# Four-layer graph network on one core: the Pool queue stores the attention rows that it gathered, two groups behind, and the groups of the statistics stage move into the first attention pass

### Which function is being tuned?

```
x = x + L0(h)   two graph attention layers (gatA, gatB in the kernel)
x = x + L1(h)   three graph convolutions (gcn0, gcn1, gcn2), batch statistics over
                the four feature blocks, one linear layer
x = x + L2(h)   attention of edge rows to nodes:
    two_edge = concat(split(edge_attr, 2))            # 100000 rows of 128
    out_idx  = concat([receivers, senders])
    logits   = sum(two_edge * node_attr[out_idx]) / sqrt(F)
    attn     = segment softmax of logits over out_idx
    agg      = segment_sum(two_edge * attn, out_idx)
    x        = concat([agg, node_attr]) @ W + b
x = x + L3(h)   a filtered neighbourhood sum
```

### Which lines change?

`AttrFetch` gets a method `step`, which gathers group k and then, from the third group on, stores group k - 2 from the same queue, and `finish`, which stores the last two and waits until all are stored. All stores move from SP's list to POOL's. The groups are divided anew: 48 in `pairs`, 40 in each source pass, none in the statistics stage, and 40 (with 4 slots) in the attention pass of side D. These last 40 are groups 64 to 103 of side S, which is read only in the next pass.

```
-FETCH = {"pairs": 56, "source": 46, "norm": 14}
-HOLD = {"pairs": 8, "source": 6, "norm": 6}
-FIRST = {"pairs": 0, "source": 56, "norm": 194}
+FETCH = {"pairs": 48, "source": 40, "attention": 40}
+HOLD = {"pairs": 8, "source": 6, "attention": 4}
+FIRST = {"pairs": 0, "source": 48, "attention": 168}
+LAG = 2
...
+    def step(self, pool, k):
+        self.gather(pool, k)
+        if k >= LAG:
+            self.store(pool, k - LAG)
+
+    def finish(self, pool):
+        for k in range(max(0, FETCH[self.kind] - LAG), FETCH[self.kind]):
+            self.store(pool, k)
+        self.all_stored(pool)
...
@@ count_pairs, SP @@
-                while done < (g - 5) * FETCH["pairs"] // NG_ITEMS:
-                    attr.store(sp, done)
-                    done += 1
-            for k in range(done, FETCH["pairs"]):
-                attr.store(sp, k)
...
-            attr.all_stored(sp)
@@ count_pairs, POOL @@
                 while done < (g + 1) * FETCH["pairs"] // NG_ITEMS:
-                    attr.gather(pool, done)
+                    attr.step(pool, done)
                     done += 1
+            attr.finish(pool)
@@ attention_pass @@
+        if side == "D":
+            attr = AttrFetch(nc, C, ph, a, "attention", FIRST["attention"])
+
+            @block.gpsimd
+            def _(pool):
+                for k in range(FETCH["attention"]):
+                    attr.step(pool, k)
+                attr.finish(pool)
@@ source_pass @@
             for k in range(FETCH["source"]):
-                attr.gather(pool, k)
+                attr.step(pool, k)
+            attr.finish(pool)
...
         def _(sp):
-            done = 0
             for i in range(LOADS, NT):
                 sp.wait_ge(summed, i - LOADS + 1)
                 sp.dma_start(held(i), by_source[i]).then_inc(strip_in[i % LOADS], 16)
-                while done < (i - LOADS) * FETCH["source"] // (NT - LOADS):
-                    attr.store(sp, done)
-                    done += 1
-            for k in range(done, FETCH["source"]):
-                attr.store(sp, k)
-            attr.all_stored(sp)
@@ gcn_layers, the statistics stage @@
-            attr = AttrFetch(nc, C, ph, a, "norm", FIRST["norm"])
-
-            @block.gpsimd
-            def _(pool):
-                for k in range(FETCH["norm"]):
-                    attr.gather(pool, k)
-
-            @block.sync
-            def _(sp):
-                for k in range(FETCH["norm"]):
-                    attr.store(sp, k)
-                attr.all_stored(sp)
```

More of the change, by code:

```diff
@@ L693, in _ @@
             sp.wait_ge(C.pairs_cleared, 16 * KEPT_STRIPS)
-            lanes, done = range(LANES - 1), 0
+            lanes = range(LANES - 1)
             for g in range(NG_ITEMS):
@@ L1124, in _, with attention_pass @@
             turns(pe, step)
-def attention_pass(nc, C, name, side, ht, acc, run, cont):
+def attention_pass(nc, C, name, a, side, ht, acc, run, cont):
     W = F + 1
@@ L2066, in attention_layer @@
         for side in "DS":
-            attention_pass(nc, C, name + side, side, ht, accs[side], run[side], cont[side])
+            attention_pass(nc, C, name + side, a, side, ht, accs[side], run[side], cont[side])
         with Phase(nc, name + "a") as ph:
```

### What did one profiled run look like?

One profiled execution on the slowest core, in us unless ns is written; L12 is line 12 of the kernel. 1 busy time (PEld: TensorE's weight loads), 2 busy tenths in 40 slices (PEclk: granted clock), 3 DMA queues, 4 the chain that ended last, 5 costly groups with the idle time before them and its releaser, 6 DMA issues. The chain is left out here.

```text
span 6448.7 us, 88107 instructions
## 1 busy us (share of the span) xinstructions
PE 3350.8 (52%) x20820; PEld 2500.4 (39%) x20821; DVE 3708.4 (58%) x13503; ACT 1198.0 (19%) x3916; POOL 3098.7 (48%) x3167
## 2 busy tenths in 40 slices
PE   1000110016662666356638877968964988942333
PEld 0000010004442555345525544545554777732333
DVE  9200830049994777667777437337354888875444
ACT  0000000005551111011100000000003988930000
POOL 2777177726761777367730550541571000005775
PEclk9999999988886555555558888878987999975555
DMA  7000000006662333243327677657742434401112
GB/s 291 3 3 3 22 3 3 3 12 175 191 185 85 78 77 77 28 84 78 77 45 134 140 156 136 151 131 144 170 110 59 114 100 119 114 23 47 49 50 45
DMA packets 942678, 567.18 MB, mean 88 GB/s; under 512 B 598770, under 2 KB 873436, under 8 KB 938460
## 3 DMA queue, kind: packets, MB, share of 16 engines
q1 hardware_dynamic: 841820, 405.86, 24.7%
q0 software_dynamic: 100608, 158.42, 11.6%
HBM read 384.62 MB, written 179.43 MB: 87 GB/s over the span
## 5 line engine op out<-in xcount | busy, mean ns | idle before, releaser
L796 POOL DMA_INDIRECT fild_g<-table,fild_ring x416 | 427.6, 1028 | 1102.5 <-ACT fild_ring L810 978.7
L235 POOL DMA_INDIRECT recordsS<-sortS_rS,sortS_addrS x416 | 425.4, 1023 | 262.9 <-DVE sortS_addrS L276 136.5
L796 POOL DMA_INDIRECT gatAp_g<-table_heads,gatAp_ring x416 | 429.3, 1032 | 246.3 <-issue 123.7
L796 POOL DMA_INDIRECT gatBp_g<-table_head,gatBp_ring x416 | 411.6, 990 | 237.8 <-issue 122.8
L235 POOL DMA_INDIRECT recordsD<-sortD_rD,sortD_addrD x392 | 401.1, 1023 | 221.8 <-issue 119.1
L860 PE MATMUL fild_ps<-fild_g,fild_oh 128*128 128x128 f32 x832 | 213.2, 438 | 396.0 <-DMA fild_g<-table,fild_ring 267.4
L756 PE MATMUL pairs_p_b<-pairs_blk,pairs_oh 128*128 128x256 f16 x1024 | 294.1, 313 | 177.0 <-DVE pairs_oh L743 134.7
L860 PEld LDWEIGHTS fild_ps<-fild_g,fild_oh 128*128 128x128 f32 x832 | 185.2, 327 | 423.9 <-DVE fild_oh L912 198.0
L154 POOL DMA_INDIRECT gcn0e_held_attr<-in_edge_attr,recD x184 | 178.8, 971 | 354.1 <-POOLq L86 262.2
L771 ACT CAST pairs_blk<-pairs_p_b 128x512 f16<-128x512 f32 x512 | 285.2, 587 | 219.0 <-PE pairs_p_b L758 160.8
L154 POOL DMA_INDIRECT gcn2e_held_attr<-in_edge_attr,indexS x184 | 178.9, 972 | 281.2 <-POOLq L86 189.5
(11 more groups left out here) (656 smaller groups left out, 10465.5 us busy)
## 6 DMA issues: line engine op xcount, KB each, us to landing
gcnw_strip<-pairs SPq DMA_DIRECT2D x150, 800.0 KB, 6.5
pairs<-pairs_blk SPq DMA_DIRECT2D x768, 64.0 KB
pairs<-sortD_blank SPq DMA_DIRECT2D x27, 1600.0 KB, 38.0
attD_g<-attrD SPq DMA_DIRECT2D x104, 256.0 KB, 3.6
attS_g<-attrS SPq DMA_DIRECT2D x104, 256.0 KB, 3.6
pairs<-pairs_blk POOLq DMA_DIRECT2D x256, 64.0 KB, 2.3
attrD<-pairs_held_attr SPq DMA_DIRECT2D x56, 256.0 KB, 2.5
gatAp_rowb<-locD SPq DMA_DIRECT2D x104, 128.0 KB, 3.0
```

Of the source, the lines that this page charges most:

```text
L235: pool.indirect_dma_start(self.rec_dram, bass.IndirectOffsetOnAxis(ap=self.addr[:, c:c + 1], axis=0), self.r[:, c, :], None, bounds_check= ...
L796: pool.indirect_dma_start(rows(u, k), None, table, bass.IndirectOffsetOnAxis(ap=ring[:, u, k:k + 1], axis=0)).then_inc(gathered[u], 16)
```

### How long did it take before?

| | us |
|---|---|
| median of 3 runs | 6442.14 |
| lowest, highest | 6439.19, 6449.53 |
| the profiled execution | 6450.52 |
| its span, first to last instruction | 6448.7 |

### Did it help?

The edit saved 1.5% of the run time.

The change takes 6352.55 us (median of 4 runs, 6346.87 to 6354.84) against 6445.34 us for the kernel before on the same chip (4 runs, 6439.19 to 6449.53): ratio 0.9854, 95% interval 0.9842 to 0.9866. By the medians 92.8 us are gained. The profiled executions are 6354.84 and 6450.52 us, 95.7 us apart; 99.4 were forecast.

A forecast was written before the change was run, and what follows sets the result against it. Bound by the row fetch's tails and by strips issued late behind SP's stores. 40.9 + 23.5 + 32.6 + 4.4 - 2 = 99.4 us off 6442.1 gives 6343 us; 8-in-10 range 6326 to 6384.

The forecast's parts named there:

- narrower range: The forecast's own range without rivals, 6328 to 6370 us, from its terms' bounds and the runs' spread.
- Strips, forecast 40.9: Source passes: strip loads issued when PE frees slots, 25 strips in 205.2 us; 12.4, 13.0 and 15.5 us go.
- Tails, forecast 23.5: Source passes: the block ends with DVE, 1.2 us behind it; 9.5, 8.7 and 5.3 us go.
- SP's 46 stores per pass go: Source passes: without these stores in SP's list, each strip load is issued when PE frees its slot; 40.9 us.
- POOL's margin, forecast 24 us: gcn0's source pass: POOL done near 3790, DVE at 3813.9, leaving 24 us free, 0.6 us for each store.
- Statistics stage, forecast 32.6: 14 groups leave and the stage ends with DVE; 33.84 - 1.2 = 32.6 us go.
- `pairs`, forecast 4.4: End of `pairs`: POOL's last store landed at 1975, next phase near 1976 instead of 1980.4; 4.4 us go, between -2 and 8.
- Attention pass D, forecast -2: POOL's 40 groups stay under the 371 us pass; DVE's slower mask operations charged 2 us, bounds 0 and 8.
- Strips that stay late: Rival, source passes: transfers, not SP's list, delay strips; only 58.5 us gained, 6384 us; 7 in 100.
- POOL's waits: Rival, source passes: stores wait 1 us each for gathers and POOL becomes the bound; 6391 us; 4 in 100.
- a store by bytes: Rival: a 256 KB POOL store costs 2.22 us, POOL done 67 us later in source passes; 6474 us; 3 in 100.
- DVE standing still: Rival, attention pass D: each of 160 gathers holds DVE for half or all of itself; 6418 or 6494 us; 4 in 100.

The follow-up runs named there:

- queue_only: The change with the groups divided as in the kernel before (56, 46 per source pass, 14 in statistics), POOL storing them; 6429.67 us against 6438.28 before.
- groups_only: The change's new division of groups, but SP stores in `pairs` and the source passes as in the kernel before; 6336.81 us, ratio 0.9843 to that kernel.
- again: The changed kernel run once more without any edit; 6352.01 us, ratio 0.9853 to the kernel before.
- lag0: The changed kernel with each group stored right behind its own gathers instead of two groups behind; 6621.31 us, one run.
- pairs_smooth: The changed kernel with the 48 groups of `pairs` spread over 244 of 256 steps, POOL storing; 6339.09 us, ratio 0.9839 to the kernel before.
- lag1: The changed kernel with stores one group behind their gathers instead of two; 6357.22 us, one run.
- tail_sp: groups_only with the groups of `pairs` finished 16 steps early and SP storing POOL's lane in those steps; 6356.61 us, ratio 0.9855 to the kernel before.

### Why the prediction came out right

**The time.** 6343 forecast, 6352.55 measured, in the range of 6326 to 6384. The saving was forecast as 99.4 us and is 95.7 in the profiled executions, 92.8 by the medians. The prediction's narrower range, 6328 to 6370, is not what its terms add up to: 23 us up and 6 down with the spread of the runs make about 6334 to 6373. The result lies in either.

**Strips, forecast 40.9.** From the starts and ends of the strips: 12.5, 6.7 and 16.2 us, 35.3. gcn0 and gcn2 are within 0.7 us. gcn1 misses 6.3 us. The step that failed is the one that took the landing of a strip for 6.6 us, at most 7.8, everywhere: one landed after 20.4 us, beside gathers of padding. Before, group 101 stood at the end of gcn0 and groups 102 and 103 at the start of gcn1, and no strip landed later than 7.8 us.

**Tails, forecast 23.5.** 9.7, 9.4 and 6.0 us, 25.1. Right in size, wrong in the cause. The prediction read the end of the passes as SP's last group stores, which was one half: POOL's queue ended at least as late. Its last gather ends at 3828.4. Its drain, the instruction at the block's end that waits until POOL's queue is empty, before:

```profile
L86 POOLq DRAIN  x2: 41/11735/23429, 3813.2 to 3836.9; - x2
```

The long one begins at 3813.2, runs beside the last gathers and ends at 3836.7, behind SP's last store that had landed by 3835.3. The prediction had no term for a drain.

**Who earned it.** This is where the explanation was wrong. The prediction gave 40.9 us to SP's list, and "SP's 46 stores per pass go" was the step that failed. Queue_only did just that and gained 8.6 us; groups_only left it out and gained 101.5. The step measured PE's gaps while a second list, POOL's, was as late. In the three source passes queue_only gains 21 us, groups_only 66 and both edits together 60: the fewer groups give it alone. The sum came out because both edits stood in one change, and because the prediction had counted POOL's list with 40 groups, not 46; for its account of the strips the agreement is luck.

**POOL's margin, forecast 24 us.** POOL's last store has landed by 3792.8, near the forecast 3790, but its drain lasts from 3793.2 to 3802.5, and DVE's phase begins at 3813.7: DVE being done at 3812.7, the margin is 10 us, so a store of 0.584 + 10 / 40 = 0.83 us would have used it up, not one of 1.16 as the prediction had it.

**Statistics stage, forecast 32.6.** 34.3; right, and for the reason given.

**`pairs`, forecast 4.4.** 1.8. DVE's own part became 3 us shorter, and the tail 1.2 us longer. "Landed 2.3 us later: 1975, and the next phase near 1976" failed: the last store had landed by 1967.8, earlier than that, and then came 8.6 us of drain.

**Attention pass D, forecast -2.** -3.5, and -5.7 in again, inside the bound of -8. The pass took 371.4 us in queue_only, without groups, and also in lag0, whose gathers come at a slower pace. The mask operation's median did not move (347 ns, had 348). Beside POOL's work and behind its end, the same operation in the change:

```profile
L1209 DVE TENSOR_SCALAR attD_pen<-attD_rowb,iota_col x69: 345/347/551, 4862.2 to 5097.7; 128x512 bf16<-128x512 bf16 x69
...
L1209 DVE TENSOR_SCALAR attD_pen<-attD_rowb,iota_col x35: 345/347/351, 5101.0 to 5216.2; 128x512 bf16<-128x512 bf16 x35
```

No mask operation is stretched by more than 0.2 us, a fifth of a gather. The Trainium skill, "SBUF — State Buffer", section "SBUF: two separate sides", has certain DVE operations wait for the whole of a GpSimd operation that started first. This trace does not show that, neither in these rows nor in the pass, where 160 gathers cost at most 5.7 us; which DVE operations the page means, no row tells. The other direction the trace before does show, in the statistics stage:

```profile
4837.91 3.49 DVE L1473 TENSOR_TENSOR gcn_xc<-gcn_xc,gcnn_stat 128x3200 f32<-128x3200 f32 x1
...
4838.21 4.01 POOL L154 DMA_INDIRECT gcnn_held_attr<-in_edge_attr,indexS  x1 [0.30 <-issue]
```

The gather ends 0.82 us behind the DVE operation, and so do the other 15 gathers there that take over 3 us.

**The rivals.** Strips that stay late, POOL's waits (1.4 us in gcn0), a store by bytes (0.584 us) and DVE standing still: none came. lag0 is the second of them, made to happen.

### What carries over to other kernels?

Where two lists of two engines are both late, cut one and see what the next is: a gap on one engine's row is not worth its length until every list that ends the phase has been followed to its last instruction, the block's drain included. Cutting the work in a full stage and putting it under long cover gave the whole gain here; moving it from one full queue to another gave 8.6 us. Where a queue is near its pace (SP in `pairs`, 1.6 of 1.96 us), a kernel can afford neither a fourth lane nor a bunch.

### What did the hardware show that was not expected?

POOL's queue needs time to drain at a block's end after its last transfer has landed: 8.6 us behind `pairs`, 9.3 in each source pass of the change, 7.8 in pairs_smooth's `pairs`, 4.7 in queue_only's gcn0, and only 2.6 in lag1's and 2.5 in lag0's gcn0. In tail_sp, where POOL's queue was free 39 us before SP's last store was issued, it still took 9.7 us, the last 3.1 us of POOL's gathers among them, so it is not the meeting that takes the time. It is no constant, then, and the rows do not say what sets it.

Gathers whose 128 row numbers are all the same are slow on the DMA engines, not on POOL: POOL took 0.945 us for them as for all, but with them the engines moved 125 GB/s at a share of 0.97 (123 at 1.00 in again), and without them 194 at 0.82. A strip load beside them took 20.4 us in place of 6.4. Before the change such gathers also stood in gcn0, gcn1 and the statistics stage, and no strip was late by them (7.8 us at most).
